# A language-model tower on one core: token experts selected in pairs by masked copies, bias products on 128 rows, chunk stage reordered

## What was changed

In the token stage two tiles are one unit: their products fill three PSUM banks, of two sets, and VectorE copies each expert's 256 columns into `h` under the one-hot column as a mask, five times, and adds the bias product at the end. `h` and the one-hot rows are cleared by GpSimd at the start, and the bias product runs on 128 rows, most of them zero. ScalarE no longer copies the bias.

In the chunk stage `k` and `q` are transposed by TensorE, and ScalarE takes each token's squared norm from PSUM with an accumulating Square, 128 columns at a time. The Abs, Exp and Ln of quads 1 to 3 stand together ahead of the first quad's loop body. A quad's turn of `ke` and its first product stand in the quad before it. `v` is turned from where it lies, with no copy by GpSimd. The loop is written out. In the windowed attention the output bias product takes 128 rows of ones and of a weight whose other rows are zero.

```diff
                 xm_ready = sem("xm_ready")
                 turned = sem("tok_turned")
...

                 @block.gpsimd
                 def _(pool):
+                    pool.memset(ohT[:, :, :], 0.0).then_inc(oh_cleared, 1)
+                    pool.memset(h[:, :, :], 0.0).then_inc(h_cleared, 1)
                     pool.wait_ge(ids_in, 16)
                     for t in range(T):
                         pool.indirect_dma_start(emb[:, t, :], None, emb_gate,
@@ -226,29 +228,29 @@
                         dve.tensor_tensor(xm[:, q % 2], emb[:, QT * q:QT * (q + 1), 0:D], mask[:, :, :],
                                           ALU.mult).then_inc(xm_ready, 1)

-                    def select(t):
-
-                        q, j = t // QT, t % QT
-                        dve.wait_ge(tok_mm, t + 1)
-                        dve.wait_ge(bias_in_h, t + 1)
+                    def select(p):
+                        q, j, base = p // 2, 2 * (p % 2), 3 * (p % 2)
+                        dve.wait_ge(tok_mm, p + 1)
+                        hp = h[:, 2 * p:2 * p + 2, :]
                         for e in range(E_TOK):
-                            y = ps[:, YA[t % 3], e * D:(e + 1) * D] if e < 4 else ps[:, YB[t % 3], 0:D]
-                            last = dve.scalar_tensor_tensor(h[:, t, :], y, onehot[:, q, j, e:e + 1], h[:, t, :],
-                                                            ALU.mult, ALU.add)
-                            if e < E_TOK - 1:
-                                dve.drain()
-                        last.then_inc(h_ready, 1)
+                            y = (ps[:, base:base + 2, e * D:(e + 1) * D] if e < 4
+                                 else ps[:, base + 2, 0:2 * D].rearrange("p (t d) -> p t d", t=2))
+                            chosen = onehot[:, q, j:j + 2, e:e + 1].bitcast(U32).to_broadcast([P, 2, D])
+                            dve.copy_predicated(hp, chosen, y)
...

                     dve.wait_ge(loaded, 48)
                     masked(0)
+                    dve.wait_ge(h_cleared, 1)
                     for q in range(NQ):
                         if q:
-                            select(QT * q - 1)
+                            select(2 * q - 1)
                         if q + 1 < NQ:
                             masked(q + 1)
-                        for j in range(QT - 1):
-                            select(QT * q + j)
-                    select(T - 1)
+                        select(2 * q)
+                    select(NP - 1)
...
-                    def experts(t):
-                        q, j = t // QT, t % QT
-                        if j == 0:
+                    def experts(p):
+                        q, base = p // 2, 3 * (p % 2)
+                        if p % 2 == 0:
                             pe.wait_ge(moved, q + 1)
-                        if t >= 3:
-                            pe.wait_ge(h_ready, t - 2)
-                        x = xmT[:, q % 2, j * P:(j + 1) * P]
-                        pe.matmul(ps[:, YB[t % 3], D:2 * D], ohT[:, q % 2, j * P:(j + 1) * P], W("tok_b", E_TOK),
-                                  start=True, stop=True)
-                        pe.matmul(ps[:, YB[t % 3], 0:D], x, W("tok_w")[:, 4 * D:5 * D], start=True,
-                                  stop=True).then_inc(tok_bias, 1)
-                        pe.matmul(ps[:, YA[t % 3], :], x, W("tok_w")[:, 0:4 * D], start=True,
-                                  stop=True).then_inc(tok_mm, 1)
+                        if p >= 2:
+                            pe.wait_ge(h_ready, p - 1)
+                        for side in range(2):
+                            j = 2 * (p % 2) + side
+                            at = j * P
+                            x = xmT[:, q % 2, at:at + P]
+                            pe.matmul(ps[:, base + 2, (2 + side) * D:(3 + side) * D], ohT[:, q % 2, at:at + P], W("tok_b"),
+                                      start=True, stop=True)
...
                 @block.scalar
                 def _(act):
-                    def move(q):
+                    act.wait_ge(oh_cleared, 1)
+                    for q in range(NQ):
                         act.wait_ge(turned, q + 1)
                         if q >= 2:
-                            act.wait_ge(tok_mm, QT * (q - 1))
+                            act.wait_ge(tok_mm, 2 * (q - 1))
                         act.copy(xmT[:, q % 2, :], ps[:, 6, :])
-                        act.copy(ohT[:, q % 2, :], ps[0:E_TOK, 7, :]).then_inc(moved, 1)
-
-                    move(0)
-                    for t in range(T):
-                        act.wait_ge(tok_bias, t + 1)
-                        act.copy(h[:, t, :], ps[:, YB[t % 3], D:2 * D]).then_inc(bias_in_h, 1)
-                        if t % QT == 1 and t // QT + 1 < NQ:
-                            move(t // QT + 1)
+                        act.copy(ohT[0:E_TOK, q % 2, :], ps[0:E_TOK, 7, :]).then_inc(moved, 1)
...
-                v_in = sb("c_v_in", [P, QN], F32, st)
-                mag = sb("c_mag", [P, QN], F32, st)
...
                 qe = sb("c_qe", [P, 2, QN], F32, st)
...
+                def run(quad):
+                    for i in range(NQ):
+                        quad(i, i % 2, i + 1 < NQ)
...
-                    def copy_v(i):
-                        if past_first(i):
-                            pool.wait_ge(v_turned, i)
-                        pool.tensor_copy(v_in[:, :], vT[:, ds(i * QN, QN)]).then_inc(v_copied, 1)
-
                     def roots(i):
-                        pool.wait_ge(norms_out, i + 1)
-                        pool.tensor_tensor(norms[:, :], norms[:, :], half[:, :], ALU.pow)
+                        par = i % 2
+                        pool.wait_ge(k_norms, i + 1)
+                        pool.wait_ge(q_norms, i + 1)
+                        pool.tensor_tensor(norms[:, par, :], norms[:, par, :], half[:, :], ALU.pow)
                         pool.drain()
-                        pool.tensor_scalar(norms[:, :], norms[:, :], 1e-5, None, ALU.add).then_inc(root_ready, 1)
+                        pool.tensor_scalar(norms[:, par, :], norms[:, par, :], 1e-5, None, ALU.add).then_inc(root_ready, 1)

                     def quad(i, par, has_next):
                         if has_next:
-                            copy_v(i + 1)
                             roots(i + 1)
                         pool.wait_ge(ms_ready, i + 1)
                         pool.tensor_tensor(ms[:, :], ms[:, :], neghalf[:, :], ALU.pow).then_inc(fac_ready, 1)
@@ -516,24 +502,33 @@
                     pool.memset(half[:, :], 0.5)
                     pool.memset(neghalf[:, :], -0.5)
...
+                    def small(i):
+                        act.activation(mag[:, i, :], gT[:, i * QN:(i + 1) * QN], ACT.Abs)
+                        act.drain()
+                        act.activation(mag[:, i, :], mag[:, i, :], ACT.Exp, scale=-1.0)
+
                     def softplus(i):
-
-                        act.activation(mag[:, :], gT[:, ds(i * QN, QN)], ACT.Abs)
-                        act.drain()
-                        act.activation(soft[:, :], mag[:, :], ACT.Exp, scale=-1.0)
-                        act.drain()
-                        act.activation(soft[:, :], soft[:, :], ACT.Ln, bias=1.0).then_inc(soft_ready, 1)
-
-                    def squares(i):
-                        act.activation(sq[:, 0, :], kT[:, ds(i * QN, QN)], ACT.Square)
-                        act.activation(sq[:, 1, :], qT[:, ds(i * QN, QN)], ACT.Square).then_inc(sq_ready, 1)
+                        act.activation(soft[:, i, :], mag[:, i, :], ACT.Ln, bias=1.0).then_inc(soft_ready, 1)
+
+                    def norm_k(i):
+                        act.wait_ge(k_turned, i + 1)
+                        for j in range(QT):
+                            last = act.activation(square[:, 0, j, :], ps[:, 0, j * P:(j + 1) * P], ACT.Square,
+                                                  accum_out=norms[:, i % 2, j:j + 1])
+                        last.then_inc(k_norms, 1)
+
+                    def norm_q(i):
+                        act.wait_ge(q_turned, i + 1)
+                        for j in range(QT):
+                            last = act.activation(square[:, 1, j, :], ps[:, 2, j * P:(j + 1) * P], ACT.Square,
+                                                  accum_out=norms[:, i % 2, QT + j:QT + j + 1])
+                        last.then_inc(q_norms, 1)

...
+                    def take_ke(i):
+                        act.wait_ge(ke_turned, i + 1)
+                        act.copy(ke_tok[:, :, :].rearrange("p t d -> p (t d)"), ps[:, 2, :]).then_inc(ke_ready, 1)
+
                     def quad(i, par, has_next):
                         if has_next:
-                            softplus(i + 1)
-                        act.wait_ge(ke_turned, i + 1)
-                        act.copy(ke_tok[:, :, :].rearrange("p t d -> p (t d)"), ps[:, 2, :]).then_inc(ke_ready, 1)
-                        if has_next:
```

(156 more changed lines are left out.)

25 lines of the change are left out of this document (7 added, 18 removed).

## What the kernel has to compute

```python
# token part: every token's masked embedding goes through the one expert that its gate selects
gate = gate_table[ids] * 128
mask = (arange(128) < gate) + frac                    # frac is below 1e-9
eidx = clip(floor(mask.sum(-1) / 25), 0, 4)
y_all = einsum('bsd,eod->bseo', emb_table[ids] * mask, expert_w) + expert_b
h = einsum('bseo,bse->bso', y_all, one_hot(eidx, 5))

# gated linear attention: k, q, v = silu(short_conv(layernorm(h) @ W)), alpha = log_sigmoid(gate) / 16
k = k / (norm(k) + 1e-5); q = q / (norm(q) + 1e-5)
# for each chunk of 64 tokens, with S the running state:
ca = cumsum(A)
Qe, Ke = Q * exp(ca), K * exp(-ca)
O = Qe @ S + tril(Qe @ Ke.T) @ V
S = exp(end)[:, None] * S + (exp(end - ca) * K).T @ V
h += (O * rsqrt(mean(O * O) + 1e-6) * norm_w) @ Wo.T

# then: a mixture of 8 experts, windowed attention (its output is ctx @ Wo + bo), a mixture of 64 experts
```

## The kernel as it stood

| what | us |
|---|---|
| median of 3 runs (lowest, highest) | 904.31 (901.09, 906.28) |
| the profiled execution, its span | 897.8, 896.0 |
| TensorE busy, VectorE busy | 612.1, 444.4 |
| ScalarE busy, GpSimd busy | 278.8, 311.8 |
| token stage, from the span's start | about 0 to 65.8 |
| projections | about 65.8 to 114.5 |
| chunk stage | about 114.5 to 196.8 |
| everything behind it | about 197 to 896 |

### One profiled run, no edit

How to read it: one execution, slowest core, us unless ns; L and a number is a source line. 1 busy time by engine, 2 the same in 40 slices (tenths; PEclk the granted TensorE clock), 3 DMA queues, 4 the chain that set the end, 5 groups by cost and what they waited for, 6 DMA issues and landing times. The chain is left out here.

```text
span 896.0 us, 11339 instructions
## 1 busy us (share of the span) xinstructions
PE 612.1 (68%) x3181; PEld 482.6 (54%) x3188; DVE 444.4 (50%) x1552; ACT 278.8 (31%) x663; POOL 311.8 (35%) x331
## 2 busy tenths in 40 slices
PE   3876649955427997687988888312999896553443
PEld 1432148845414665476877777201899896541222
DVE  3686754536321324565888877550333363320334
ACT  1114474310011221274755553000444443110100
POOL 7001012213651033243055555663000354157370
PEclk9787855555555999878999998555999999676676
DMA  6000044219614021100011111114455575122120
GB/s 218 6 1 0 1 164 188 118 58 428 277 38 126 25 57 50 39 27 22 1 37 35 35 33 36 41 42 123 112 142 149 157 181 136 39 61 63 53 76 29
DMA packets 68793, 76.73 MB, mean 86 GB/s; under 512 B 7808, under 2 KB 59264, under 8 KB 67328
## 3 DMA queue, kind: packets, MB, share of 16 engines
q1 hardware_dynamic: 60032, 58.18, 19.4%
q0 software_dynamic: 8704, 17.85, 7.1%
HBM read 42.19 MB, written 34.08 MB: 85 GB/s over the span
## 5 line engine op out<-in xcount | busy, mean ns | idle before, releaser
L2081 POOL DMA_INDIRECT g_got<-y_sorted,n_pos x96 | 91.0, 948 | 168.3 <-DMA y_sorted<-t_y 103.2
L1432 POOL DMA_INDIRECT x_spread<-s_xn_all,n_pos x96 | 96.0, 1000 | 70.1 <-DVE n_pos L1643 35.3
L2111 PE MATMUL ps<-wexp,t_xT 128*128 x320 | 82.8, 403 | 4.6 <-ACT t_xT L2179 4.6
L2234 DVE COPY t_aT<-ps 128x512 f32<-128x512 f32 x40 | 27.6, 691 | 82.3 <-PE ps L2120 60.0
L2111 PEld LDWEIGHTS ps<-wexp,t_xT 128*128 128x128 f32 x320 | 60.0, 197 | 14.4 <-issue 5.7
L2222 DVE SCALAR_TENSOR_TENSOR h<-g_got,n_wts,h 128x128 f32<-128x128 f32 x96 | 33.8, 352 | 47.5 <-DMA g_got<-y_sorted,n_pos 40.1
L1888 PE MATMUL ps<-w_pT,w_vp 128*128 128x256 f32 x128 | 42.9, 420 | 19.2 <-DVE w_pT L1540 13.8
L2130 PE MATMUL ps<-wexp,t_aT 128*128 x320 | 46.4, 292 | 12.8 <-DVE t_aT L2234 12.8
L2130 PEld LDWEIGHTS ps<-wexp,t_aT 128*128 128x128 f32 x320 | 42.9, 208 | 13.0 <-issue 13.0
L2120 PE MATMUL ps<-csb,t_a 128*128 128x128 f32 x160 | 26.1, 289 | 27.7 <-DVE t_a L2241 27.7
L1196 PE MATMUL ps<-m_w,x_xT 128*128 x80 | 43.2, 622 | 2.6 <-ACT x_xT L1241 2.5
(11 more groups left out here) (359 smaller groups left out, 1525.6 us busy)
## 6 DMA issues: line engine op xcount, KB each, us to landing
wexp<-in_w SPq DMA_DIRECT2D x8, 1536.0 KB
x_spread<-c_zeros SPq DMA_DIRECT2D x20, 512.0 KB, 2.6
t_xin<-x_spread SPq DMA_DIRECT2D x40, 256.0 KB
y_sorted<-t_y SPq DMA_DIRECT2D x40, 256.0 KB
m_w<-in_w SPq DMA_DIRECT2D x2, 1536.0 KB
m_xin<-x_spread SPq DMA_DIRECT2D x10, 256.0 KB
y_sorted<-x_y SPq DMA_DIRECT2D x10, 256.0 KB
x_spread<-s_xn_all,n_pos POOLq DMA_INDIRECT x96
```

The lines of the kernel that those rows point to most:

```text
L1432: pool.indirect_dma_start(x_spread, bass.IndirectOffsetOnAxis(ap=pos[:, s, k, j:j + 1], axis=0), xn_all[:, s * AT + j, :], None).then_inc( ...
L2081: pool.indirect_dma_start(got[:, t % SLOTS, k, :], None, ysorted[0:groups * QT * P, :], bass.IndirectOffsetOnAxis(ap=pos[:, t // 2, k, t % ...
L2111: last = pe.matmul(ps[:, 2 + 2 * s + j // 2, (j % 2) * 2 * F1:(j % 2 + 1) * 2 * F1], xT[:, s, j, :], wflat[:, ds(starts[j], 2 * F1)], star ...
L2234: dve.tensor_copy(aT[:, 1 - s].rearrange("p t q -> p (t q)"), ps[:, 1, :]).then_inc(aT_ready, 1)
```

## Measured

New time over old: 0.9853, so faster.

The changed kernel takes 892.01 us (median of 10 runs, 883.0 to 893.88) where the kernel before takes 902.7 (10 runs, 899.36 to 908.62): ratio 0.9853, 95% interval 0.9815 to 0.9890, about 13 us faster. The profiled execution spans 889.0 us, against 896.0.

A forecast was written before the change was run, and what follows sets the result against it. Only the two early stages could move, with TensorE the slower engine over much of the token stage and 15.2 of a quad's 17.0 us; about 1 us won and 1 lost sum to zero: 904 us, range 896 to 911.

The forecast's parts named there:

- about 1 us won in the token stage: Token stage: VectorE's selection saves 7 us over eight pairs, but TensorE is slower over much of it, so 1 us won.
- about 1 us lost in the chunk stage: Chunk stage: 1.5 us won in all over the quads, against about 3 us lost to earlier softplus work.
- The bias product "only gets deeper": Attention, in the 699 us behind the two early stages: work is kept, the bias product only gets deeper; no price given.
- Selection by pairs wins 1 us: Token stage: a pair's selection takes VectorE 3.0 us instead of 3.9; the last stands alone at the end; 1 us won.
- The chunk stage loses 3 us at its start: Chunk stage start: softplus of three quads before the first copy of ke moves it from 127.9 to about 132 us.
- A quad's work on TensorE stays nearly the same, so a quad wins 0.4 us: Chunk stage: of a quad's 17.0 us TensorE's 15.2 stay nearly the same; filling the 0.41 us output-copy wait wins about 0.4.
- The 1.38 us of waiting for the state: Chunk stage, each quad: TensorE's wait for the state, 1.38 us, was said to stay.
- The strongest way to the other side: Pairs hold TensorE's fast clock from 35 to 50 us, unrolled chunk loop sheds waits: 897 us; chance of faster 0.27.

## Looking back

### Why the prediction of no change was wrong

The prediction was 904 us (range 896 to 911), a change of nothing, from about 1 us won in the token stage and about 1 us lost in the chunk stage, which works in quads of four tiles of 128 tokens. The kernel takes 892.01 us, about 13 us less (1.5%, ratio 0.9853), and the saving has two parts of about the same size that add up: the bias products on 128 rows alone gave a ratio of 0.9908 (0.9878 to 0.9938), the new chunk stage alone 0.9935 (0.9897 to 0.9972), and the product of the two is 0.9844. The main cause of the first is that a bias product of few rows made TensorE's whole group of products longer (1.69 us a tile against 1.31); of the second, that TensorE did a quad's work at a higher granted clock (in the second quad 11.0 us of work in place of 15.2).

**The bias product "only gets deeper": this step failed.** The prediction said this of the attention's bias product and gave no price to the token stage's either, though it named TensorE as the slower engine there. The profile before hides the price: a product of 5 rows and one of 128 rows beside it have nearly the same mean duration (395 and 392 ns). The cost of the 5 rows was in the spacing. At the full clock a tile's three products took 1.69 us with 5 rows in the bias product and 1.31 with 128, at half the clock 3.16 and 2.56, and all three products came closer, not the bias product alone. With only the bias products changed, the kernel took 891.8 us against 899.27; with only the token bias put back on 5 rows the changed kernel lost it again (892.97 against 897.13, ratio 0.9941 where the whole change has 0.9853). The Trainium skill, page "TensorEngine Tiling (Array Packing)", section "Key Properties", says that a change of tiling mode drains TensorE. The trace agrees in that 0.38 us a tile go away when all products have 128 rows; whether a product of 5 rows runs as such a mode, no run here shows.

The stage had more room than the prediction saw. With 5 rows at half the clock a tile of 3.15 us is longer than VectorE's 2.0 for its selection, and the stage is as long as the clock makes it. In the profiles of five kernels whose token stage is that of before, it ended at 65.4, 65.6, 65.8, 71.8 and 72.2 us (mean 68.2); in five with 128 rows, four of them with pairs, at 62.2 to 63.1 (mean 62.7). The profile that the prediction was read from had one of the short stages. In the kernel before, the stretch from 35 to 52 us ran at a granted clock of 0.50 throughout; with only the rows changed it was 0.60 from 35.0 to 39.1 us and 0.96 from 39.1 to 46.6. That the rows raise the clock isn't shown: with 5 rows another profile had 1.00 from 14 to 50 us and 0.50 behind it. In the attention a bias product and the product beside it take 0.83 us with one row and 0.45 with 128; how much of that reaches the end is not shown, as the stage took 226.0 to 229.4 us in five profiles with one row and 223.8 to 227.3 in six with 128.

**Selection by pairs wins 1 us: right in its price, not shown as a gain.** A pair costs VectorE 3.0 us as estimated, and the last one stands alone at the end. With 128 rows the stage ended at 62.2 to 63.1 us in four profiles with pairs and at 62.8 in the one with single tiles.

**The chunk stage loses 3 us at its start: right in kind, too large.** From the stage's start to VectorE's first operation on the state it took 16.57 us before and 18.42 after, so 1.85 us are lost.

**A quad's work on TensorE stays nearly the same, so a quad wins 0.4 us: this step failed.** The instructions do stay nearly the same, but their time does not: TensorE's busy time in a quad fell from 15.2 us to 13.7, 11.0 and 11.1, the quads from 17.0 to 15.5, 14.6 and 15.1 us, and the granted clock rose from 0.60 to 0.64, 0.77 and 0.66. The prediction read 15.2 us as a fixed amount of work; it was work mostly at half the clock. In the changed kernel TensorE got its full clock within each quad, so that in the second the eight one-column sums took 0.95 us in place of 1.87. The 1.38 us of waiting for the state, counted as fixed, became 3.6: about half of what TensorE saved in the second and third quad is given back there, as VectorE doesn't get faster (an operation on the state takes 0.42 us in both kernels). That the clock moves a quad's length is shown within one kernel: with the next quad's front (the turn of `ke` and its first product) put back behind the output product, nearly the same instructions took 16.2 us at a clock of 0.55 and 13.0 at 0.87, with the same work on VectorE.

**Which part of the chunk stage brings its share is not settled.** The norms by transposes alone gave nothing (ratio 0.9995, quads of 17.07 us), nor did the softplus taken out of the quads alone (1.0018, quads of 15.5 to 17.3); both had the loop written out, so that doesn't bring it either. Nor do the early front and the gap it fills: with the front put back the wait for the output copy returned, the stage took 71.8 us and the kernel a ratio of 0.9800. Undoing the norms in the changed kernel left 0.9925 and undoing the softplus 0.9876, which is not told apart from the whole change. Filling TensorE's gap of 0.41 us in the kernel before, by moving the one-column sums there, made the kernel slower (913.03 us against 899.27). So no single part was found that carries the gain; that at least two together raise the clock and leave room for it is what remains, and how much each gives is open. The Trainium skill, page "TensorE: Matmul & The Clock Gate", section "What's actually happening", says that the half clock is the default and that activity releases it. The quads of the changed kernel agree, as the full clock came after unbroken work and was lost behind a wait of 3.6 us; but it was kept through waits of 2.2 us in one kernel and of 4.2 in another and lost at one of 2.2 in a third, so the waits alone don't foretell it.

The strongest way to the other side that the prediction named was 897 us, from pairs that keep TensorE at its fast clock and an unrolled loop that sheds waits. It came nearest to the time, but not for its reasons: the rows alone brought the token stage's gain without pairs, the unrolled loop alone brought none, and the wait for the state grew.

### What to carry to other kernels

Look at the start-to-start spacing of a short product and of its neighbours, not at the mean duration of each: a product with few rows between products of 128 rows can make its neighbours longer too, and filling it up with zero rows took that away here. Place the wait for their clearing behind the table load: here ScalarE's first load came to stand behind it, and of the 1.5 us by which the first products started later 1.28 are that load. Where the granted clock is about 0.6, TensorE's busy time isn't an amount of work; price it at both levels of the clock, and ask what the other engines leave of the difference. A stage whose length hangs on the clock has several lengths, so compare it over several profiles before its room is read from one.

### What the runs showed that was not expected

- A 5-row product among 128-row products costs 0.38 us a tile at the full clock (1.69 against 1.31 us) and 0.60 at half of it (3.16 against 2.56); a 1-row product between two of 128 rows costs 0.38 as well (0.83 against 0.45).
- Nearly the same instructions of TensorE ran their chunk quads in 16.2, 13.0 and 11.4 us at granted clocks of 0.55, 0.87 and 1.00, and the same token stage ended at 65.4 to 72.2 us.
- In the kernel before, with the rows alone and with the norms alone, all nine quads took 17.0 to 17.1 us at a granted clock of 0.60, though TensorE was busy for 15.2 to 15.3 us in the first two and 14.4 in the third: less work did not shorten a quad there.
- An accumulating Square of 128 columns out of PSUM costs ScalarE 0.25 us from one to the next, the separate reading of the accumulator included: 131.00, 131.25 and 131.50 us are the starts of three such readings in the changed kernel.
